# Mixing the output weights of the middle layer by pairs of rows, in two column halves

**Profile.** One profiled execution on the slowest core, in us unless ns is written; L12 is line 12 of the kernel. 1 busy time (PEld: TensorE's weight loads), 2 busy tenths in 40 slices (PEclk: granted clock), 3 DMA queues, 4 the chain that ended last, 5 costly groups with the idle time before them and its releaser, 6 DMA issues.

```text
span 1622.8 us, 28609 instructions
## 1 busy us (share of the span) xinstructions
PE 1524.7 (94%) x8929; PEld 1067.6 (66%) x8929; DVE 1189.2 (73%) x1868; ACT 981.3 (60%) x1529; POOL 1031.2 (64%) x855
## 2 busy tenths in 40 slices
PE   4999999998887999999999999888999999999996
PEld 3677777777554644444444444378999998999985
DVE  7788888888827777777777776275777777777774
ACT  6433333334724478888888877746777766766773
POOL 3788888885307588888888887502555555555553
PEclk8999999999998999999999999999999999999998
DMA  7344444445763967777776872581444444444443
GB/s 256 108 131 134 136 142 142 142 132 131 207 176 110 211 163 188 200 187 187 198 190 185 201 188 68 178 303 29 78 78 78 79 78 79 79 78 73 75 77 52
DMA packets 111131, 224.27 MB, mean 138 GB/s; under 512 B 12992, under 2 KB 12992, under 8 KB 110144
## 3 DMA queue, kind: packets, MB, share of 16 engines
q1 hardware_dynamic: 94560, 185.10, 40.3%
q0 software_dynamic: 15904, 37.23, 13.2%
q10 hardware_dynamic: 576, 0.79, 0.2%
HBM read 146.71 MB, written 75.84 MB: 137 GB/s over the span
## 4 chain that ended last, share of the span: by engine, by line
PE 33%; DMA 24%; issue 4%; DVE 4%; ACT 2%; POOL 1%; SPq 0%; ACTq 0%; POOLq 0%; DVEq 0%
DMA out_rows<-XN,slots 22%; PE pB L1471 10%; PE pO L1481 8%; PE pA L1453 7%; PE pO L1494 4%; PE pO L1645 1%; DMA XN<-normed_rows,slots 1%; PE pA L1633 1%; PE pB L1462 1%; PE pA L1549 1%; POOL out_rows L1435 1%; DVE low L1827 1%; DVE XN L2010 0%; DMA qs<-q_low 0%; DVE XN L1944 0%
## 5 line engine op out<-in xcount | busy, mean ns | idle before, releaser
L1827 DVE TENSOR_REDUCE low<-pA 128x2 f32<-128x1024 f32 x256 | 307.0, 1223 | 109.4 <-PE pA L1453 95.8
L1722 ACT ACTIVATE pt<-pB 128x512 f32<-128x512 f32 x512 | 287.7, 594 | 89.7 <-PE pB L1471 81.1
L1435 POOL DMA_INDIRECT out_rows<-XN,slots x71 | 196.9, 2773 | 217.9 <-DMA out_rows<-XN,slots 170.1
L436 PE MATMUL y<-kv,toep 128*128 128x288 f32 x1280 | 326.0, 411 | 9.0 <-DVEq L63 5.8
L436 PEld LDWEIGHTS y<-kv,toep 128*128 128x128 f32 x1280 | 238.0, 190 | 96.8 <-DVEq L63 34.0
L1633 PEld LDWEIGHTS pA<-XN,fc 128*128 128x128 f32 x2272 | 265.6, 192 | 10.9 <-issue 5.6
L1633 PE MATMUL pA<-XN,fc 128*128 128x128 f32 x2272 | 266.4, 276 | 5.0 <-DVE XN L1990 4.0
L1471 PE MATMUL pB<-qs,ks 98*128 98x512 f32 x512 | 226.9, 446 | 3.3 <-ACT pt L1722 2.4
L1471 PEld LDWEIGHTS pB<-qs,ks 98*128 98x128 f32 x512 | 95.6, 188 | 192.2 <-ACT pt L1722 149.2
L406 ACT ACTIVATE ym<-y 128x384 f32<-128x384 f32 (+1 forms) x128 | 52.6, 411 | 228.9 <-PE y L436 228.9
L1787 ACT ACTIVATE proj_high<-WP 128x2048 fp32r x71 | 135.7, 1912 | 83.6 <-PE pO L1645 83.6
(11 more groups left out here) (294 smaller groups left out, 2448.4 us busy)
## 6 DMA issues: line engine op xcount, KB each, us to landing
ks<-ctx_high SPq DMA_DIRECT2D x62, 256.0 KB, 4.6
qs<-q_high SPq DMA_DIRECT2D x62, 256.0 KB, 6.1
kc<-in_ctx_conv SPq DMA_DIRECT2D x32, 384.0 KB, 5.5
XN<-in_x SPq DMA_DIRECT2D x16, 512.0 KB, 9.8
toep<-kernel_and_skip SPq DMA_DIRECT2D x32, 256.0 KB, 3.5
ct<-in_ctx SPq DMA_DIRECT2D x16, 512.0 KB, 6.6
ctx_high<-kh SPq DMA_DIRECT2D x16, 512.0 KB, 4.5
ctx_low<-kl SPq DMA_DIRECT2D x16, 512.0 KB, 5.2
```

The costliest lines, as they stand in the source:

```text
L436: m = pe.matmul(y[half].rearrange("p (l n) c -> p l n c", l=CB)[:, l, :, 0:PAIRS], toep[u][:, (l - s) * P:(l - s + 1) * P], kv[u][:, half, ...
L1435: pool.indirect_dma_start(out=out["out"], out_offset=bass.IndirectOffsetOnAxis(ap=slots[:, j:j + 1], axis=0), in_=ys[j % 2], in_offset=Non ...
L1722: act.activation(pt[s][:, h, :], bank(u, n), ACT.Exp, scale=SCALE1).then_inc(s_exp, 1)
L1827: dve.tensor_reduce(ap(low[u % 2], t % CB * NH + t // CB, [[NH, 2], [1, 1]]), pA[n % 2], op=ALU.max, axis=AX.X, negate=True).then_inc(s_re ...
```

**Timings so far.**

| | us |
|---|---|
| median of three executions | 1622.12 |
| lowest, highest | 1619.13, 1624.82 |
| span of the profiled execution | 1622.8 |
| TensorE busy (matmul) | 1524.7 (94%) |
| VectorE busy | 1189.2 (73%) |
| GpSimd busy | 1031.2 (64%) |
| ScalarE busy | 981.3 (60%) |

**Reference program.**

```python
# E, H, C = 32, 64, 512;  16 sequences of 256 rows
routing = softmax(where(mask > 0, gated, neg), axis=-1)              # (b, e)
v_all = einsum('btc,ehc->bteh', hidden_states, w_v)
combined = einsum('be,bteh->bth', routing, v_all * mask[:, None, :, None])
w_o_dyn = einsum('be,ehd->bhd', routing, o_weights)                  # (16, 64, 512): the change is here
final_output = einsum('bth,bhd->btd', combined, w_o_dyn)
```

**Change tried.** Rows are mixed by pairs: row 2i goes to partitions 0 to 63 of a PSUM bank, row 2i+1 to partitions 64 to 127, and one copy of 128x512 evicts both. WOS holds all four groups of rows instead of two, so the copies wait for no store. w_o is loaded in four chunks of four rows each, with one semaphore per chunk. A store now takes every second row of a group of four, and there are 32 instead of 16. TensorE runs 6 filling products behind the transpose of the routing, and 2 behind each pair.

```diff
             WV = sb(st, "WV", [P, HR, C])
             room = sb(st, "room3", [P, 2 * GR * C])
-            WOS = ap(room, 0, [[GR * C, 2], [C, GR], [1, C]])[0:HQ * B]
+            GP = GR // 2
+            HRP = HR // 2
+            WOS = ap(room, 0, [[GP * C, HR // GR], [C, GP], [1, C]])
...
-            p_o = [pk[2 + i][0:HQ * B, :] for i in range(2)]
+            p_o = [[pk[2 + i][w * HQ * B:(w + 1) * HQ * B, :] for w in range(2)] for i in range(2)]
...
                 sp.wait_ge(s_srm, (TH * HELD[-1] + TH) // 4)
-                for hq in range(HQ):
-                    sp.dma_start(WOin[hq * E0:(hq + 1) * E0], a["w_o"][:, hq * HR:(hq + 1) * HR, :]).then_inc(s_wo, 16)
                 for n in range(HR // GR):
-                    sp.wait_ge(s_wa, (n + 1) * GR)
+                    sp.wait_ge(s_wvo[n], 16 * HQ)
                     for hq in range(HQ):
-                        sp.dma_start(WO[:, hq * HR + n * GR:hq * HR + (n + 1) * GR, :],
-                                     WOS[hq * B:(hq + 1) * B, n % 2]).then_inc(s_wst[n % 2], 16)
+                        sp.dma_start(WOin[hq * E0:(hq + 1) * E0, n * GR:(n + 1) * GR],
+                                     a["w_o"][:, hq * HR + n * GR:hq * HR + (n + 1) * GR, :]).then_inc(s_wvo[n], 16)
+                for n in range(HR // GR):
+                    sp.wait_ge(s_wa, (n + 1) * GP)
+                    for w in range(2):
+                        for hq in range(HQ):
+                            lo = hq * HR + n * GR + w
+                            sp.dma_start(WO[:, lo:lo + GR - 1:2, :],
+                                         WOS[(w * HQ + hq) * B:(w * HQ + hq + 1) * B, n]).then_inc(s_wst[n % 2], 16)
                 for n in range(2):
-                    sp.wait_ge(s_wst[n], 16 * HQ * HR // GR // 2)
+                    sp.wait_ge(s_wst[n], 16 * 2 * HQ * HR // GR // 2)
...
-                sp.wait_ge(s_wp2, HR)
+                sp.wait_ge(s_wp2, HRP)
...
                 for g in range(HQ):
                     m = pe.matmul(p_rm[g * E0:(g + 1) * E0, :], t["rm"], ident[0:B, 0:B], start=True, stop=True)
                 m.then_inc(s_pe, 1)
+                stir(pe, pk[5], 6)
                 pe.wait_ge(s_rb, 1)
                 pe.wait_ge(s_act, 1 + 2 * HR)
-                pe.wait_ge(s_wo, 16 * HQ)
                 pe.wait_ge(s_ev, UNITS)
-                for r in range(HR):
-                    if r >= 2:
-                        pe.wait_ge(s_wa, r - 1)
-                    pe.matmul(p_o[r % 2], RB, WOin[:, r, :], start=True, stop=True).then_inc(s_wp2, 1)
+                for i in range(HRP):
+                    if i % GP == 0:
+                        pe.wait_ge(s_wvo[i // GP], 2 * 16 * HQ)
+                    after(s_wa, pe, i - 1)
+                    for w in range(2):
+                        m = pe.matmul(p_o[i % 2][w], RB, WOin[:, 2 * i + w, :], start=True, stop=True)
+                    m.then_inc(s_wp2, 1)
+                    stir(pe, pk[5], 2)
...
-                pe.wait_ge(s_wa, HR)
+                pe.wait_ge(s_wa, HRP)
...
-                for r in range(HR):
-                    act.wait_ge(s_wp2, r + 1)
-                    n = r // GR
-                    if r % GR == 0 and n >= 2:
-                        act.wait_ge(s_wst[n % 2], 16 * HQ * (n // 2))
-                    act.activation(WOS[:, n % 2, r % GR, :], p_o[r % 2], ACT.Copy).then_inc(s_wa, 1)
+                for i in range(HRP):
+                    act.wait_ge(s_wp2, i + 1)
+                    act.activation(WOS[:, i // GP, i % GP, :], pk[2 + i % 2], ACT.Copy).then_inc(s_wa, 1)
```

More of the change, by code:

```diff
@@ L564, in _build @@
             (s_con, s_in4, s_act, s_e0, s_ot, s_t1, s_x1, s_bn, s_mv, s_t2, s_ev, s_gs, s_rs, s_srm, s_ctr, s_dve, s_pe,
-             s_sr, s_rm, s_rb, s_wp, s_wd, s_wp2, s_wa, s_hold, s_wo, s_back, s_pc, s_cb, s_py, s_q, s_ql, s_st, s_part, s_sum) = [
+             s_sr, s_rm, s_rb, s_wp, s_wd, s_wp2, s_wa, s_hold, s_back, s_pc, s_cb, s_py, s_q, s_ql, s_st, s_part, s_sum) = [
                 sem(n + "_3", st) for n in (
@@ L568, in _build @@
                     "s_srm", "s_ctr", "s_dve", "s_pe", "s_sr", "s_rm", "s_rb", "s_wp", "s_wd", "s_wp2", "s_wa", "s_hold",
-                    "s_wo", "s_back", "s_pc", "s_cb", "s_py", "s_q", "s_ql", "s_st", "s_part", "s_sum")]
+                    "s_back", "s_pc", "s_cb", "s_py", "s_q", "s_ql", "s_st", "s_part", "s_sum")]
             s_wst = [sem(f"s_wst3{i}", st) for i in range(2)]
             s_w = [sem(f"s_w3{i}", st) for i in range(4)]
-            s_wv = [sem(f"s_wv3{i}", st) for i in range(HR // GR)]
+            s_wvo = [sem(f"s_wvo3{i}", st) for i in range(HR // GR)]
             block = st.enter_context(nc.Block())
@@ L602, in _ @@
                         sp.dma_start(WV[hq * E0:(hq + 1) * E0, n * GR:(n + 1) * GR, :],
-                                     a["w_v"][:, hq * HR + n * GR:hq * HR + (n + 1) * GR, :]).then_inc(s_wv[n], 16)
+                                     a["w_v"][:, hq * HR + n * GR:hq * HR + (n + 1) * GR, :]).then_inc(s_wvo[n], 16)
                 for n, b in enumerate(HELD):
@@ L964, in weights @@
                     if n < HR:
-                        act.wait_ge(s_wv[r // GR], 16 * HQ)
+                        act.wait_ge(s_wvo[r // GR], 16 * HQ)
                         act.activation(junk, WV[:, r, :], ACT.Copy, accum_out=wsum[:, r:r + 1]).then_inc(s_act, 1)
```

**Outcome.** The edit hardly moved the run time (-0.29%).

The changed kernel takes 1618.30 us (median of 20 executions, 1615.69 to 1623.41). The kernel before, timed beside it, takes 1623.37 us (median of 20, 1618.27 to 1628.05). The ratio is 0.9971, with a 95% interval of 0.9961 to 0.9981: 4.7 us less, between 3.1 and 6.3 us (the two medians differ by 5.1 us). The profiled executions have spans of 1616.0 and 1622.8 us.

What follows compares the result with a forecast made beforehand. TensorE was taken as the limit in a serial stretch of the middle layer: mixing of 8 x (1.00 + 0.59) = 12.7 us ends at 459.3 instead of 466.8 us, 7.5 us less. Likeliest 1614.8 us, 8 in 10 between 1610.5 and 1619.5.

Steps and rivals of the forecast that it cites:

- the sum: w_o mixing: 8 x (1.00 + 0.59) = 12.7 us, end at 459.3 instead of 466.8 us, 7.5 us less.
- The wait: Ahead of the w_o mixing: wait for the last of w_o removed, start at about 446.6 instead of 449.7 us.
- the clock: Start of the w_o mixing: first 5 us after the wait run at a granted clock of 0.53, a slow start.
- the cost of a pair: w_o mixing: two rows in separate PE column halves, four passes 1.00 us, plus two filling products 0.59 us.
- the step that carried the gain to the end: Behind the mixing: w_v product, outer products and next layer hang on TensorE and move with it, 7.5 us less.
- The step that charged the wait twice: w_o mixing: idle time costs once as a wait (445.6 to 449.7 us), again as a slow start at 0.53.
- The filling, a term taken for granted: w_o mixing: two filling products added per pair, 0.59 us, with ScalarE's eviction hidden behind them.
- all that follows moves with it: Behind the mixing: w_v product, outer products and next layer hang on TensorE and move with its 7.5 us.
- The stores: SyncE's queue: 32 stores at 0.44 us keep it 14 us; rows back by about 472 us, wanted at about 478.
- the rival that would have held the outer products until 490 us: Scattered-row stores at about 0.8 us each, slow landings, outer products at about 490 us, kernel 1626 us; no separate chance given.

**Why the prediction was right, and where its steps missed.**

The prediction had 1614.8 us, between 1610.5 and 1619.5; measured were 1618.3 us, inside the range and 3.5 us above the likeliest time. About 1.3 of these 3.5 us are the starting point: it took the kernel before at 1622.1 us (three executions), and over 20 it has 1623.4. The rest is gain that didn't come: the sum took off 7.5 us (the likeliest time, 7.3), and 4.7 us (3.1 to 6.3) are there. The wait, the clock and the cost of a pair came as forecast; the step that carried the gain to the end did not.

**What the gain is.** The main cause is the wait for the whole of w_o, and the lowered clock behind it. Before, TensorE had the routing at 445.6 us, stood until 449.7 us for the last of four 1 MB transfers, and then ran its first stretch (450 to 455 us) at a granted clock of 0.53. In the changed kernel the mixing starts at 446.8 us and that stretch runs at 1.00. The product behind the mixing starts 6.9 us earlier: 2.9 us because the mixing starts earlier, and 4.0 us because it is shorter (13.1 instead of 17.1 us), of which 2.4 us are the clock and 1.5 us what the pairs win over their filling. With w_o in four chunks, each with its own signal, and nothing else of the change, the kernel took 0.9947 (0.9929 to 0.9965) of the time before, no less of a gain than the whole change. With the whole change except that w_o was loaded and signalled in one piece, it took 0.9999 (0.9985 to 1.0013). TensorE then stood 2 us for the load again, the second pair of rows took 1.98 us instead of 1.08 us, and the product behind the mixing started 4.8 us later than in the changed kernel.

**The clock.** The step that charged the wait twice, as a wait and as a slow start, was right. With 16 filling products put into the old wait, and nothing else, the 16 rows took 14.6 us instead of 17.1. The TensorE: Matmul & The Clock Gate page of the Trainium skill, Part 1, says that the throttled clock is the default and activity releases it. The traces agree: at 450 to 455 us, behind the long wait, the granted clock was near the lower of its two levels (0.53, where 0.5 is 1.2 GHz), and in the stretch behind, in which TensorE was busy for 11.62 of 12 us, it was 1.00 (2.4 GHz). That stretch of the kernel before (length, busy us of each engine, granted clock, DMA share, GB/s):

```profile
455.00:467.00 12.00, 11.62 (x28) 2.56 (x26) 0.00 (x0) 7.64 (x14) 0.00 (x0) 1.00 0.65 120
```

**The pairs.** The prediction took four 512-wide passes in two column halves to cost 1.00 us, from passes that alternate halves of the rows. Measured: 1.01 us. With the filling left out it is 0.93 us, at full clock throughout. This term was sound.

**The filling, a term taken for granted.** The prediction charged 0.59 us per pair (measured 0.64) and asked no further. But the filling bought nothing once the chunks had removed the wait. Without any of it the eight pairs took 7.45 us instead of 13.1, the granted clock stayed at 1.00, and the kernel took 0.9933 (0.9911 to 0.9955) of the time before. So the filling behind the pairs eats 5.7 us of what the pairs win. This is why pairs and filling, with w_o loaded in one piece, moved the start of the w_v product by only 2.1 us, and the chunks alone by 4.9 us. That these two add up to the 6.9 us of the whole change is in part luck: in the trace with the chunks alone the routing came 1.4 us later than before.

**The step that missed: "all that follows moves with it".** Up to the next layer it holds: the outer products start 6.96 us earlier, against 7.5 forecast, and the distance from them to the next layer's first work is 36.3 us in all eight traces (before, changed, and six variants). Behind that it doesn't hold. By time, the kernel with the chunks alone gained 8.6 us (5.7 to 11.5) though its w_v product starts only 4.9 us earlier, the changed kernel with TensorE waiting for all four chunks gained 0.2 us (-2.6 to 2.9) though it starts 5.5 us earlier, and the changed kernel itself has 4.7 us for 6.9.

In the traces, the stage between the start of the last attention score product and the first product of the experts takes 87.0 to 88.6 us in the three kernels whose outer products start late, from 483.9 us on (before, before with filling in the wait, and changed with w_o loaded whole), and 89.3 to 93.7 us in the five that start them early. The granted clock in the stretch 1000 to 1100 us goes with it, though this stretch doesn't begin at the same work in every kernel. Here before, changed, and changed with the wait for all chunks, in this order, one fence each (length, busy us of each engine, granted clock, DMA share, GB/s):

```profile
1000.00:1100.00 100.00, 86.75 (x617) 55.55 (x617) 51.26 (x141) 60.79 (x144) 31.83 (x34) 0.97 0.57 200
```

```profile
1000.00:1100.00 100.00, 88.31 (x606) 58.94 (x604) 49.62 (x136) 59.49 (x143) 28.15 (x31) 0.91 0.56 200
```

```profile
1000.00:1100.00 100.00, 88.22 (x576) 56.18 (x576) 46.49 (x135) 56.41 (x126) 29.60 (x33) 0.88 0.56 200
```

The granted clock is 0.97, 0.91 and 0.88, and the stage takes 87.9, 90.9 and 93.7 us; over all eight traces the two shortest stages have 0.95 and 0.97 and the two longest 0.88. TensorE has short gaps there, and where the clock falls differs from trace to trace. This is TensorE in the same piece of work, first of the kernel before and then of the changed one:

```profile
1075.31 1.06 PE L1556 MATMUL pA<-WP,wr 128*32 128x512 f32 x8
...
1078.22 3.37 PE L112 MATMUL pA<-ident 128*128 128x128 f32 x28
1083.23 0.27 PE L1584 MATMUL pO<-run,every 128*128 128x8 f32 x1 [1.63 <-DVEq L1906]
```

```profile
1070.75 1.73 PE L1564 MATMUL pA<-WP,wr 128*32 128x512 f32 x8
...
1076.06 5.84 PE L112 MATMUL pA<-ident 128*128 128x128 f32 x28
1081.65 0.25 PE L1592 MATMUL pO<-run,every 128*128 128x8 f32 x1
```

The products ahead of the filling take 5.3 instead of 2.9 us (1076.06 - 1070.75, and 1078.22 - 1075.31). The 14 filling products take 2.5 us more as well, but only 0.6 us of that counts, since the kernel before waits 1.63 us for VectorE behind them. At this point the changed kernel is 1.6 us ahead, where it was 4.8 us ahead at the start of the stage; 2.2 us had been lost before, between the next layer's first work and that start (507.8 against 505.6 us). The granted clock of the changed kernel at 1073 to 1083 us is 0.60, and that of the kernel before at 1070 to 1085 us 1.00.

The start of the experts' products is then only 1.8 us ahead (1114.1 against 1115.9 us), and in this one execution the experts took 5.0 us less (501.9 against 506.9 us to the end), which no run explains and which brought the span back to 6.8 us less. So in this pair of traces almost nothing of the 6.9 us is missing at the end; the 2.2 us that are missing in the measured time must come from the other executions, of which there is no trace. The tails, from the first outer product to the end, are 1136.9 to 1143.0 us in the five early kernels and 1135.6 to 1136.8 us in the three late ones; the means differ by 3.2 us (1139.3 and 1136.1). This points the same way, but with one trace of each kernel, and with three of the five taken in executions 2 to 5 us above the median of their kernel, it doesn't show how much belongs to the kernel and how much to the execution. That stays open.

One further source lies ahead of the mixing. In three traces, before and changed among them, the 20 filling products ahead of the routing took 5.9 to 6.4 us; in the other five they took 7.35 to 7.45 us, and the routing reached RB about 1.3 us later, counted from the load of w_o. In the kernel before, the wait for w_o ended later still, so this cost nothing. With the chunks nothing covers it: it moves the mixing. The changed kernel's trace is one with the early routing, so its executions with the late one would gain about 1.3 us less than 6.9. How many these are, no run shows.

**The stores.** The prediction put them off the path, and the rival that would have held the outer products until 490 us didn't come. They took 0.50 us each in the queue on average instead of 0.44, and the loads of the stored rows were issued by 469.9 us, 9 us ahead of the outer products; such a load landed 2.9 us after its issue (median). Without the filling the issue was still 3.7 us ahead (469.95 against 473.69 us), and the outer products waited for no DMA.

**What to carry to other kernels.**

Where one engine waits for one large load, split its signal before making the work behind it faster: the first quarter in time removed both the wait and the slow clock that followed it. Filling products kept the clock up only where there was an idle gap to bridge; behind every pair, where TensorE had the next pair ready, they cost 5.7 us and gave nothing back. A wait also hides delays ahead of it: once it is gone, look at what then comes last, here the routing. And a gain in the middle of a long kernel is not yet a gain at its end: compare the later stages of the two traces at their granted clocks before counting it.

**What the runs showed of the hardware.**

- Two float32 products of 64 output columns each, in different column halves, ran side by side: four 512-wide passes in 0.93 us (7.45 us for eight pairs), against 1.85 us for two rows one after the other in the same half (14.8 us for 16 rows).
- The 20 filling products ahead of the routing are the same in all eight kernels and took from 5.93 to 7.45 us, with the granted clock at 440 to 445 us between 0.96 and 0.50. The shortest times go with the highest granted clocks (5.93 us at 0.90, 6.01 at 0.96), the longest with the lowest (7.35 to 7.45 us at 0.50 to 0.59). In the kernel with the chunks alone they ended 1.4 us after the routing was ready (445.95 against 444.57 us) and delayed it, so filling can itself stand on the path when the clock is low.
- w_o in 16 transfers of 256 KB had landed 21.1 us after the first was issued (448.1 - 427.03 us, in the kernel that waits for all four chunks, where 448.1 is the last issue at 434.7 plus the longest landing of 13.4 us and TensorE's wait ended at 448.17), in four of 1 MB, in the kernel before, after 22.6 us (449.5 - 426.93 us, with 428.3 + 21.2 us).
